# A graph layer's short row block, summed transposed between other blocks' products

**Profiler page.** The page is one execution under the profiler, slowest core; times in us unless marked ns, Lnnn a source line. Parts: engine busy times, 40 slices in busy tenths (PEclk is TensorE's granted clock), DMA queues, the critical chain, the costliest instruction groups (busy, mean ns, idle before and its releaser), DMA issues.

```text
span 439.2 us, 8773 instructions
## 1 busy us (share of the span) xinstructions
PE 428.7 (98%) x2510; PEld 238.9 (54%) x2510; DVE 323.8 (74%) x706; ACT 212.0 (48%) x453; POOL 225.7 (51%) x209
## 2 busy tenths in 40 slices
PE   8999999999999999998999999999999999999995
PEld 5445554555455455545665665565565566566544
DVE  4998889888989997787847766676774776765144
ACT  5477767776776557133523522432352352153433
POOL 5147667666762003925539726744852973675200
PEclk9999999999999999999999999999999999999999
DMA  8844232233123327213302322312031141921011
GB/s 277 290 73 110 96 123 39 107 98 121 47 100 104 119 46 154 33 28 64 107 17 45 120 31 39 110 30 51 17 112 29 41 126 17 157 30 31 15 46 73
DMA packets 38037, 35.96 MB, mean 82 GB/s; under 512 B 30335, under 2 KB 30716, under 8 KB 35950
## 3 DMA queue, kind: packets, MB, share of 16 engines
q1 hardware_dynamic: 32942, 30.66, 27.9%
q10 hardware_dynamic: 2592, 4.72, 3.6%
q0 software_dynamic: 2464, 0.11, 0.5%
HBM read 27.54 MB, written 1.38 MB: 66 GB/s over the span
## 4 chain that ended last, share of the span: by engine, by line
PE 87%; DVE 9%; issue 2%; DVEq 1%; ACT 1%
PE bank L1175 30%; PE bank L1335 28%; PE bank L1311 13%; DVE oh L1022 7%; PE bank L1359 5%; PE bank L1216 5%; PE bank L1196 2%; PE bank L1239 2%; PE bank L1247 1%; PE bank L1185 1%; DVE t L959 1%; PE bank L1203 1%; DVE oh L1017 1%; DVE acc L940 0%; ACT acc L670 0%
## 5 line engine op out<-in xcount | busy, mean ns | idle before, releaser
L1335 PE MATMUL bank<-Hb 128*128 (+1 forms) x700 | 164.7, 379 | 0.0
L1175 PE MATMUL bank<-whl,XT 128*128 128x512 f16 x600 | 141.7, 378 | 0.0
L1335 PEld LDWEIGHTS bank<-Hb 128*128 128x128 f16 x700 | 68.2, 98 | 65.2
L1022 DVE TENSOR_SCALAR oh<-iota,edges 128x210 f16<-128x210 f16 x240 | 99.1, 481 | 0.0
L565 POOL DMA_INDIRECT table<-code_i,table_at x76 | 75.7, 996 | 43.7 <-issue 43.7
L1175 PEld LDWEIGHTS bank<-whl,XT 128*128 128x128 f16 x600 | 56.5, 97 | 55.5
L491 POOL TENSOR_TENSOR Hb<-t,Hb 128x512 f32 (+1 forms) x30 | 34.7, 1156 | 94.1 <-ACT Hb L684 94.1
L684 ACT ACTIVATE Hb<-t 128x512 f32 (+1 forms) x30 | 18.9, 630 | 114.4 <-DVE t L959 59.5
L1017 DVE TENSOR_TENSOR oh<-iota,edges 128x768 f16<-128x768 f16 x40 | 48.8, 1219 | 29.1 <-PE bank L1216 29.1
L497 POOL TENSOR_TENSOR whl<-wf,whl 128x512 f16<-128x512 f32 x28 | 36.3, 1318 | 35.0 <-ACT whl L661 34.8
L1080 DVE TENSOR_TENSOR Hb<-bank,Hb 128x512 f16<-128x512 f32 x50 | 34.5, 691 | 14.6 <-ACT Hb L756 14.4
(11 more groups left out here) (112 smaller groups left out, 450.9 us busy)
## 6 DMA issues: line engine op xcount, KB each, us to landing
wf<-in_w_dram SPq DMA_DIRECT2D x16, 1024.0 KB
bias<-in_b_dram ACTq DMA_DIRECT2D x17, 256.0 KB, 3.3
table<-code_i,table_at POOLq DMA_INDIRECT x76
wf<-in_w_dram SPq DMA_DIRECT2D x2, 512.0 KB, 7.1
acc<-in_xt_dram SPq DMA_DIRECT2D x1, 1024.0 KB, 5.7
Hb<-in_x_dram SPq DMA_DIRECT2D x1, 1024.0 KB
out_dram<-Hb SPq DMA_DIRECT2D x4, 256.0 KB
Hb<-in_xt_dram SPq DMA_DIRECT2D x3, 320.0 KB, 5.0
```

Of the source, the lines that this page charges most:

```text
L1022: last = v.tensor_scalar(oht[:, par, j, :], iota1[:, 0:TW], edges[:, 1, ds(c, 1)], None, ALU.is_equal)
L1175: last = nc.tensor.matmul(dest[:, :], XT[:, k, xh, m * P:(m + 1) * P], whl[:, wslot, wh, k * D:(k + 1) * D], start=(k, xh, wh) == mm[0] an ...
L1335: last = nc.tensor.matmul(bank[nb][:, :], lhs[:, kb, nb * P:(nb + 1) * P], Hb[:, ds(slots[d], 1), kb, hl, :].rearrange("p a d -> p (a d)") ...
```

**Old kernel.**

| | us |
|---|---|
| time before, median of 3 (lowest, highest) | 440.39 (440.11, 441.05) |
| the profiled execution's own time | 440.94 |
| its span | 439.2 |
| TensorE busy with products (2,510 of them) | 428.7 (98%) |
| TensorE loading weights, over the products | 238.9 (54%) |
| VectorE busy | 323.8 (74%) |
| ScalarE busy | 212.0 (48%) |
| GpSimd busy | 225.7 (51%) |

**Reference program.**

```python
def _L0_gnn_ref(input, heads, tails, rel, W_self, b_self, W_rel, b_rel):
    h_self = input @ W_self.T + b_self
    H_all = jnp.einsum('rod,nd->rno', W_rel, input) + b_rel[:, None, :]   # 16 x 625 x 512
    msg_to_heads = H_all[rel, tails]
    msg_to_tails = H_all[rel + R, heads]
    agg = segment_sum(msg_to_heads, heads, N) + segment_sum(msg_to_tails, tails, N)
    return jax.nn.relu(h_self + agg)
x = _layernorm(x + _L0_gnn_ref(x, src, dst, edge_type_8, W_self, b_self, W_rel, b_rel))
```

**Change tried.** The short block's sums are formed transposed. Its bank holds four chunks of 128 features x 113 nodes: H is the stationary operand and the 113 columns of AT or A move, 80 products of 113 columns in place of 20 of 512 per relation. In `relation` these are dealt out, one or two behind each product of blocks 1 to 3 (in relation 0, direction 0: two behind each product of blocks 2 and 3), and the short block's own portions 8, 9, 18 and 19 hold no products any more. In the last relation they stand in a row behind block 0's products, 40 for each direction; ScalarE copies the bank to memory, and four TensorE transposes in float32 bring it back to rows of nodes. `ENDS` becomes 0, 1, short, 2, 3. The self term of the short block is formed transposed too (48 products of 128 columns in place of 12 of 512), with the bias as a scalar per partition. The hardware loop on TensorE is written out. In `P2` the steps of H now follow portions 1, 3, 5, 7, 11, 13, 15 and 17 (before: 1, 3, 6, 8, 10, 13, 15, 18), the unit a1 moves from portion 4 to 2, a2 from 9 to 6; VectorE gets an order of its own, `DVE_STEPS`, in which step 0 of H is taken before the one-hots.

```diff
-ENDS = [0, NB - 1] + list(range(1, NB - 1))
+SHORT = NB - 1
+ENDS = [0, 1, SHORT] + list(range(2, NB - 1))
...
-P2 = [("a", 0), ("h", 0), None, ("h", 1), ("a", 1), None, ("h", 2), None, ("h", 3), ("a", 2), ("h", 4), None,
-      ("a", 3), ("h", 5), None, ("h", 6), ("a", 4), None, ("h", 7), None]
+P2 = [("a", 0), ("h", 0), ("a", 1), ("h", 1), None, ("h", 2), ("a", 2), ("h", 3), None, None, None, ("h", 4),
+      ("a", 3), ("h", 5), None, ("h", 6), ("a", 4), ("h", 7), None, None]
+
+DVE_STEPS = [("h", 0), ("a", 0), ("h", 1), ("a", 1), ("h", 2), ("h", 3), ("a", 2), ("h", 4), ("h", 5), ("a", 3),
+             ("h", 6), ("h", 7), ("a", 4)]
...
                     unit(0)
                     late_bias(rnd, k, odd)
                     late_high(rnd, k, odd, 0)
+                    unit(1)
                     for j in range(4):
                         t_high(rnd, k, odd, j)
-                    unit(1)
                     late_high(rnd, k, odd, 1)
+                    unit(2)
                     next_w((0, 1))
-                    unit(2)
                     next_w((2, 3))
...
+                if m == SHORT:
+                    dve.wait_ge(bself_t_in, 16)
+                    step(v.tensor_scalar(bself_t[:, :], bself_t[:, :], H_SCALE, None, ALU.mult))
+                    for c in range(KD):
+                        rows = slice(c * P, (c + 1) * P)
+                        last = v.tensor_scalar(acc[:, m, rows], bank[m][:, rows], bself_t[:, c:c + 1], None, ALU.add)
+                    last.then_inc(h_t, 1)
+                    return
...
-                    for what, j in filter(None, P2):
+                    for what, j in DVE_STEPS:
...
-                    v.scalar_tensor_tensor(y[0:rows, m, :], bank[m][0:rows, :], 0.0, xs[0:rows, m, :],
+                    sums = bank[m] if m != SHORT else b_a[0]
+                    v.scalar_tensor_tensor(y[0:rows, m, :], sums[0:rows, :], 0.0, xs[0:rows, m, :],
...
+            def short_self(k, xh, wh):
+                for c in range(KD):
+                    last = nc.tensor.matmul(bank[SHORT][:, c * P:(c + 1) * P],
+                                            whl[:, 1, wh, k * D + c * P:k * D + (c + 1) * P],
+                                            XT[:, k, xh, SHORT * P:NP], start=(k, xh, wh, c) == (0, 0, 0, 0),
+                                            stop=(k, xh, wh, c) == (KD - 1, 1, 0, KD - 1), skip_group_check=True)
+                return last
...
+                def short_product(lhs, slot, kb, hl, c, stop=False):
+                    return nc.tensor.matmul(bank[SHORT][:, c * P:c * P + LASTP],
+                                            Hb[:, slot, kb, hl, c * P:(c + 1) * P],
+                                            lhs[:, kb, SHORT * P:N], start=False, stop=stop,
+                                            skip_group_check=True)
...
+                        late = first and d == 0
+                        if s % 10 == (4 if late else 2):
+                            short = iter([(kb, hl, c) for kb in range(NB) for hl in range(2) for c in range(KD)])
+                            if d == 0:
+                                if first:
+                                    pe.wait_ge(acc_in, rnd * NB + NB)
+                                pe.wait_ge(t_in[SHORT], rnd * (R * 16) + i * 16 + 16)
-                        if d == 0 and s % 2 == 0:
+                        if d == 0 and s % 2 == 0 and nb != SHORT:
...
-                        for kb in ((0, 1, 2), (3, 4))[s % 2]:
+                        for kb in ((0, 1, 2), (3, 4))[s % 2] if nb != SHORT else ():
                             for hl in range(2):
                                 last = nc.tensor.matmul(
                                     bank[nb][:, :], lhs[:, kb, nb * P:(nb + 1) * P],
-                                    Hb[:, ds(slots[d], 1), kb, hl, :].rearrange("p a d -> p (a d)"),
-                                    start=False, stop=False, skip_group_check=True)
+                                    Hb[:, slots[d], kb, hl, :], start=False, stop=False, skip_group_check=True)
+                                if nb > late:
+                                    for of in islice(short, 2 if late else 1 + (hl == kb % 2)):
+                                        short_product(lhs, slots[d], *of)
...
+                            if nb == ENDS[0]:
+                                if d == 0:
+                                    pe.wait_ge(t_in[SHORT], rnd * (R * 16) + i * 16 + 16)
+                                else:
+                                    last.then_inc(out_mm, 1)
+                                for kb in range(NB):
+                                    for hl in range(2):
+                                        for c in range(KD):
+                                            last = short_product((AT, A)[d][par], slots[d], kb, hl, c,
+                                                                 (d, kb, hl, c) == (1, NB - 1, 1, KD - 1))
+                                if d == 1:
+                                    last.then_inc(short_mm, 1)
+                                    return
...
                     for nb in ENDS:
+                        if nb == SHORT:
+                            pe.wait_ge(identity_done, 1)
+                            pe.wait_ge(acc_ev, rnd * NB + 2)
+                            gate(pe)
+                            for c in range(KD):
+                                last = nc.tensor.transpose(b_a[0][0:LASTP, c * P:(c + 1) * P],
+                                                           acc[:, SHORT, c * P:c * P + LASTP], identity[:, :])
+                            last.then_inc(out_mm, 1)
+                            continue
...
-                with pe.Fori(0, 2) as k:
+                for k in range(2):
```

More of the change, by code:

```diff
@@ L3 @@
 from contextlib import ExitStack
+from itertools import islice
 N = 625
@@ L136, with build @@
 assert SORTED_AT + 2 < min(UNIT_AT)
-def build(nc, x, xt, ends, w_self, b_self, w, b, out):
+def build(nc, x, xt, ends, w_self, b_self, b_self_t, w, b, out):
     f32, f16, i32 = mybir.dt.float32, mybir.dt.float16, mybir.dt.int32
@@ L250, in build @@
         eps = sb("eps", [P, 1], f32)
+        bself_t = sb("bself_t", [P, KD], f32)
+        identity = sb("identity", [P, P], f32)
         most = sb("most", [1, 1], f32)
@@ L272, in build @@
         bself_in = sem("bself_in")
+        bself_t_in = sem("bself_t_in")
+        identity_done = sem("identity_done")
+        short_mm = sem("short_mm")
         w_in = [sem("w_in0"), sem("w_in1")]
@@ L387, in _ @@
             sp.dma_start(bself, b_self.to_broadcast([P, D])).then_inc(bself_in, 16)
+            sp.dma_start(bself_t[:, :], b_self_t).then_inc(bself_t_in, 16)
             reg = rounds_loop(sp)
@@ L483, in _ @@
             pool.memset(before_m[0:1, :], -1.0).then_inc(const_done, 1)
+            pool.memset(identity[:, :], 0.0).then_inc(const_step, 1)
+            pool.wait_ge(const_step, 6)
+            pool.affine_select(out=identity[:, :], in_=identity[:, :], compare_op=ALU.not_equal, fill=1.0,
+                               base=0, pattern=[[1, P]], channel_multiplier=-1).then_inc(identity_done, 1)
             reg = rounds_loop(pool)
@@ L825, in _ @@
                 nc.scalar.activation(b_h2[:, 0:HALF], bank[LAST][:, HALF:D], ACT.Copy).then_inc(half_in, 1)
+                act.wait_ge(short_mm, rnd + 1)
+                nc.scalar.activation(acc[:, SHORT, :], bank[SHORT][:, :], ACT.Copy).then_inc(acc_ev, 1)
                 for m in ENDS[:-1]:
@@ L1195, in _ @@
                             pe.wait_ge(x_hi, 3)
+                        if m == SHORT:
+                            short_self(k, xh, wh)
+                            continue
                         nc.tensor.matmul(bank[m][:, :], XT[:, k, xh, m * P:(m + 1) * P],
@@ L1202, in _ @@
                 for xh, wh in ((0, 0), (0, 1), (1, 0)):
+                    if m == SHORT:
+                        last = short_self(k, xh, wh)
+                        continue
                     last = nc.tensor.matmul(bank[m][:, :], XT[:, k, xh, m * P:(m + 1) * P],
@@ L1278, in made_for @@
                 def made_for(i):
-                    return i - SLOTS // 2 if isinstance(i, int) and i >= SLOTS // 2 else None
+                    return i - SLOTS // 2 if i >= SLOTS // 2 else None
                 def h_step(k, odd, j):
@@ L1414 @@
         "b_self": np.asarray(inputs["L0_gnn_b_self"]).reshape(1, D),
+        "b_self_t": np.asarray(inputs["L0_gnn_b_self"]).reshape(KD, P).T,
         "w": weights(inputs["L0_gnn_W_rel"])[order],
```

**Effect.** Run time went up by 3.7%.

The changed kernel takes 456.45 us (455.82 to 457.78) against 440.25 us for the kernel before in the same runs: a ratio of 1.0369, 95% interval 1.0341 to 1.0397. It is 16 us slower, where 3.8 us faster was forecast.

The account below looks back on a forecast made before the run. TensorE was taken to set the time, busy 428.7 of the 439.2 us span. Waits -3.2, short block -1.4, transposes and self term +0.8 sum to -3.8 us: 436.5 us, range 433.8 to 439.8.

Parts of the forecast that it names:

- The step that failed: At TensorE's steps of H inside the relations: 3 to 3.5 us of 3.7 us of waits go, entered as -3.2 us.
- The short block: Its products on TensorE, transposed to 113 columns: 52 ns each, 4.15 us per relation against 4.32, 1.4 us gained over eight.
- The four transposes: On TensorE at the end, turning the transposed sums back: an estimated 0.6 us added.
- The self term: On TensorE, 48 products instead of 12 for the short block: 0.2 us added.
- the feared way to the other side: Short products between long ones hold TensorE 65 ns, not 52: 640 add 8.3 us, about 445 us; chance of slower 0.12.

**Why the prediction was wrong.**

**Main cause.** The change gave VectorE a new order in which it takes step 0 of H (reads it out of the bank that all steps share), then builds a unit of one-hots (at a0, the first of a relation's five places for one), then takes step 1. Those one-hots run beside GpSimd's sums of weights and hold VectorE for over 8 us, so step 1 is taken late, and TensorE's step 2 waits for the bank: five stalls of 2.9 to 3.1 us, 15.3 us in all, each followed by a stretch at half clock. With VectorE's old order put back alone, the changed kernel took 435.98 us instead of 456.45, and the 20.5 us between them are this order's. The new order alone, put into the kernel before, took that to 452.73 us.

**How the 20.5 us divide.** The spans of the two profiled executions differ by 20.8 us (454.9 and 434.1). Both kernels have the same 3,030 products. With the new order TensorE is idle for 21.5 us of its span, with the old order for 8.1 (434.1 less 426.0): 13.4 us are idle time, nearly all of it the stalls. Its busy time is 433.4 against 426.0 us: 7.4 us for the same products are the lower clock.

**The step that failed: that taking step 0 before the one-hots would remove 3 to 3.5 us of TensorE's 3.7 us of waits.** The prediction looked at one take only. The wait of step 1 for take 0 did go, as foreseen: the 1.46 us in front of it became none. But the one-hots that no longer delayed take 0 now stood in front of take 1, and the same sum was not made for it. From the end of step 0 to the start of step 2 TensorE had about 7.8 us of work (230.1 to 237.94 us), while take 0, one unit of one-hots and take 1 held VectorE for 10.2 us (230.74 to 240.97). The difference of 2.4 us and VectorE's later start of 0.64 us make up the stall of 3.09 us but for 0.06. The old order had the one-hots of a0 before take 0; with that order put back, TensorE had 5.3 us of other work there, from the end of the H before to the end of step 0 (225.21 to 230.50 us), in which take 0 could not start anyway.

**What the sum needed, and how much of it the trace before showed.** Inside the relations of the trace before, the six one-hot instructions of a unit took 1.18 us at some places and 3.0 to 4.35 us at others, and the slow ones stood beside GpSimd's work on the weights. VectorE's timeline before:

```profile
225.72 1.19 DVE L1022 TENSOR_SCALAR oh<-iota,edges 128x210 f16<-128x210 f16 x6
231.03 4.34 DVE L1022 TENSOR_SCALAR oh<-iota,edges 128x210 f16<-128x210 f16 x6
241.24 3.02 DVE L1022 TENSOR_SCALAR oh<-iota,edges 128x210 f16<-128x210 f16 x6
```

Even with 4.35 us the sum would have been 7.2 us (0.67 for take 0, 0.94 and 4.35 for the unit, 1.27 for take 1), under the 7.8 us that TensorE had: the old durations warned of a thin margin, not of the stall. At its new place a0 met more of GpSimd's instructions: 6.84 us. In the first of the six relations that make an H it met fewer, its six took 3.96 us, and no stall came. With GpSimd's sums cut to one column in 256, and the new order kept, a0's took 2.10 us, TensorE's waits went, and the kernel took 432.21 us. Order and contention are both needed for the loss; taking away either one removes it. The Trainium skill's "SBUF — State Buffer", section "Who interferes with whom", has a rule for this: `tensor_scalar` can run in a mode that uses the port pair shared with GpSimd, and then whoever comes second is fully blocked for the other's whole instruction. The trace agrees: six instructions that need 1.19 us together took 6.84 us beside six GpSimd instructions of 1.1 to 1.8 us, and each of them ended within 0.1 us of the end of one of those. Which mode they ran in no run here shows.

**The clock, not in the sum at all.** The prediction priced a wait at its own length. Here each stall of about 3 us cost another 1.5 us (7.4 over five) because the granted clock fell to half (0.50) behind it.

**The short block: right in kind, too small.** The forecast was 52 ns for a product of 113 columns and a gain of 0.2 us per relation. In the last relation 40 of them in a row hold TensorE for 2.00 us, 50 ns each, and between long products two hold it for 0.10 us. The chain of the kernel after:

```profile
428.23 2.16 PE bank L1423 x10
430.38 2.00 PE bank L1364 x40
432.38 2.16 PE bank L1423 x10
434.54 2.00 PE bank L1364 x40
436.54 4.32 PE bank L1423 x20
440.86 0.44 PE bank L1450 x4
```

80 x 50 ns = 4.0 us against 4.32, so 0.32 us per relation and 2.6 us over eight, where 1.4 was forecast. The four transposes took 0.44 us (0.6 forecast). The self term cost nothing: the first product behind it starts at 18.63 us, 0.68 earlier than before. So the feared way to the other side, short products that would hold TensorE for 65 ns, did not come about, and the way that did come about was not named.

**Without the step that failed the forecast was near.** With the old order of VectorE the rest of the change gave 435.98 us, against 436.5 predicted. That it came so near is in part luck, as two terms missed in opposite ways: TensorE's waits in the relations fell from 3.7 to 1.2 us there, 2.5 us of the 3.2 expected, and the short block gained 2.6 us where 1.4 were forecast. TensorE's busy time fell from 428.7 to 426.0.

**What to carry to other kernels.**

When a job on a shared engine is moved to let one result through sooner, write down every result that now stands behind it, with its deadline, and make the same sum for each. Take the job's duration neither from its mean nor from its old place, but ask what another engine runs beside the new one: the mean here was 481 ns per one-hot instruction before, the slowest place inside the relations had 725 (4.35 over six), and the new place took 1,140 (6.84 over six). And price a long stall of TensorE with what the clock may cost behind it, not by its length alone: here 1.5 us for each stall of about 3.

**What the runs showed that was not expected.**

- Half clock did not follow every stall: after 1.46 us (kernel before) the clock stayed full; of the five stalls of 2.23 to 2.48 us in the kernel before with VectorE's new order alone, two were followed by half clock; all five of 2.86 to 3.11 us in the kernel after were.
- Products of 113 columns with a new stationary operand each kept nearly the column rate of the long ones between which they stood: 50 ns each, against 216 for 512 columns. Recorded weight loads of about 98 ns did not show in the distance between starts.
- Cutting GpSimd's sums did more than remove the new stalls: 432.21 us is 3.8 us under the changed kernel with VectorE's old order. No run tells how much of that is theirs in the old order.
